# One page order by expert, units of four blocks and all sums after the last expert, in a two-layer attention and mixture-of-experts kernel

**Profiler page.** The page is one execution under the profiler, slowest core; times in us unless marked ns, Lnnn a source line. Parts: engine busy times, 40 slices in busy tenths (PEclk is TensorE's granted clock), DMA queues, the critical chain, the costliest instruction groups (busy, mean ns, idle before and its releaser), DMA issues. The chain is left out here.

```text
span 1462.1 us, 34391 instructions
## 1 busy us (share of the span) xinstructions
PE 1302.9 (89%) x11447; PEld 882.2 (60%) x11447; DVE 992.6 (68%) x2798; ACT 573.4 (39%) x1696; POOL 547.8 (37%) x721
## 2 busy tenths in 40 slices
PE   7999999999998689899899898986578989988894
PEld 4666666666666456666666666665455655655563
DVE  3766666566666457888878888876455656764796
ACT  3444455455443365666655666642011101111110
POOL 1010110101010114566555565555235545654563
PEclk9999999999998699999999999997789999998997
DMA  8532313232410001111111111113699999999975
GB/s 252 150 115 80 115 65 101 94 115 69 140 52 2 29 16 41 65 53 58 51 65 66 54 55 55 40 51 107 187 297 319 313 296 295 299 278 283 261 237 195
DMA packets 132799, 198.05 MB, mean 135 GB/s; under 512 B 24165, under 2 KB 91396, under 8 KB 130704
## 3 DMA queue, kind: packets, MB, share of 16 engines
q1 hardware_dynamic: 66672, 110.22, 24.8%
q10 hardware_dynamic: 49824, 50.96, 11.3%
q0 software_dynamic: 16128, 34.67, 7.0%
HBM read 184.59 MB, written 78.25 MB: 180 GB/s over the span
## 5 line engine op out<-in xcount | busy, mean ns | idle before, releaser
L1033 POOL DMA_INDIRECT y_d<-y,xg x208 | 208.3, 1001 | 195.2 <-DVE y L1029 162.1
L1003 ACT ACTIVATE ex<-bank 128x256 f32<-128x256 f32 x104 | 39.9, 383 | 343.2 <-PE bank L998 229.8
L987 DVE COPY ex<-bank 128x512 f32<-128x512 f32 x104 | 71.9, 691 | 118.5 <-PE bank L983 107.3
L727 POOL DMA_INDIRECT xs_d<-xw,slot_id x128 | 132.9, 1038 | 36.6 <-issue 31.2
L426 ACT ACTIVATE ex<-bank,nmC 128x256 f32<-128x256 f32 x256 | 119.6, 490 | 8.6 <-DVE nmC L420 8.1
L439 PE MATMUL bank<-ident,ex 128*128 128x128 f32 x512 | 80.8, 282 | 28.6 <-DVE pTC L445 14.4
L439 PEld LDWEIGHTS bank<-ident,ex 128*128 128x128 f32 x512 | 57.1, 142 | 75.5 <-issue 32.9
L420 DVE TENSOR_REDUCE nmC<-bank 128x2 f32<-128x512 f32 x128 | 82.0, 684 | 7.8 <-PE bank L411 7.7
L983 PE MATMUL bank<-ident,xg 128*128 128x128 f32 x416 | 73.1, 302 | 11.7 <-DMA xg<-xs_d 11.7
L1029 DVE COPY y<-bank 128x512 f32<-128x512 f32 x104 | 71.6, 688 | 13.9 <-PE bank L1023 8.0
L1666 POOL COPY recxB<-recB 128x128 f32<-128x128 f32 x32 | 8.4, 291 | 177.1 <-DVE recB L1661 177.1
(11 more groups left out here) (382 smaller groups left out, 3384.0 us busy)
## 6 DMA issues: line engine op xcount, KB each, us to landing
xs_d<-zeros ACTq DMA_DIRECT2D x16, 1768.0 KB, 7.3
pTC<-in_wexp SPq DMA_DIRECT2D x104, 256.0 KB
xg<-xs_d ACTq DMA_DIRECT2D x260, 68.0 KB
cT<-in_ctx SPq DMA_DIRECT2D x32, 512.0 KB, 3.8
wh<-in_wexp SPq DMA_DIRECT2D x52, 256.0 KB
cT<-in_wexp SPq DMA_DIRECT2D x52, 256.0 KB
kTC<-in_wexp SPq DMA_DIRECT2D x52, 256.0 KB
vvC<-in_wexp SPq DMA_DIRECT2D x52, 256.0 KB
```

The source lines that it names most:

```text
L727: pool.indirect_dma_start(out=xs_d, out_offset=bass.IndirectOffsetOnAxis(ap=slot_id[z][:, k:k + 1], axis=0), in_=xw[z][:, k, :], in_offset ...
L987: T.done("dve", dve.tensor_copy(xgT[m % HELD], bk[:, :]))
L1033: pool.indirect_dma_start(out=y_d, out_offset=bass.IndirectOffsetOnAxis(ap=who, axis=0), in_=y[:, n, g, :], in_offset=None, bounds_check=l ...
```

**Timings so far.**

| | before |
|---|---|
| median of 3 runs | 1463.1 us (1457.87 to 1465.88) |
| profiled execution | 1463.5 us, span 1462.1 us |
| mean granted TensorE clock | 0.954 |
| busy: PE, DVE, ACT, POOL | 89%, 68%, 39%, 37% |
| DMA traffic, 1030 to 1440 us | 112.89 MB |

**Reference program.**

```python
logits = x @ router_w.T + expert_bias[None, :]
probs = jax.nn.sigmoid(logits)
top_w, top_idx = jax.lax.top_k(probs, TOP_K)            # 8 of 160
top_w = top_w / (jnp.sum(top_w, axis=-1, keepdims=True) + 1e-09) * ROUTED_SCALE
h1 = jax.nn.silu(jnp.einsum('th,eih->eti', x, w_gate))  # 160 x 128 x 256
routed = jnp.einsum('eti,ehi->th', h1 * combine.T[:, :, None], w_down)
shared = jax.nn.silu(x @ w_gate_shared.T) @ w_down_shared.T
return x_in + routed + shared
```

**Change tried.**

- The pages have one order, by expert. The table is one grid of 13 turns of the 32 slots; the three epochs are gone.
- The work goes in 52 units of two doubles: `up`, Silu, `flip` and the copy behind it are done once per unit, 256 more columns at a time, and `turn` of a unit stands right before `flip` of the unit before it.
- SyncE issues per unit 8 weight loads and 2 row fetches (before: per two doubles 8 and 3). ScalarE issues 6 (before: 5), four units ahead.
- No tile is summed early. Once every result has landed, all 16 tiles of `y_d` are read, 10 summed on DVE and 6 on PE with diagonal matrices.
- The words of the weight order lie in another buffer, free once the even tiles' rows are stored.

```diff
-DEEP = SLOTS // 4
-AT_ONCE = 2
+DEEP = SLOTS // 8
 PAIRS = TOKENS * TOPK
 TURNS = -(-((PAIRS + EXPERTS * (PAGE - 1)) // PAGE) // SLOTS)
 PAGES = SLOTS * TURNS
 BLOCKS = PAGES // 2
 DOUBLES = BLOCKS // 2
-EARLY = 2
-EPOCH_KEYS = 256
-EPOCHS = ((8, 9), (4, 2), (4, 2))
+UNITS = DOUBLES // 2
+AT_SP = 2
...
-            ends_epoch = [sum(tiles for tiles, _ in EPOCHS[:n + 1]) - 1 for n in range(len(EPOCHS))]
-            mark = ones_e if j == TILES - 1 else jump if j in ends_epoch else owner
...
+            dve.wait_ge(s_rows[0], 16 * TOPK * TILES // 2)
+            by_slot = lambda v: v.rearrange("o (u k t) -> o u k t", u=DEEP, k=8)
+            unit_major = lambda v: v.rearrange("o (t u k) -> o u k t", u=DEEP, k=8)
...
-            link(dve.tensor_scalar(owners, key, PAGE_BITS, EPOCH_KEYS - 1, ALU.logical_shift_right, ALU.bitwise_and))
+            link(dve.tensor_scalar(owners, key, PAGE_BITS, None, ALU.logical_shift_right))
             link(dve.tensor_tensor(same[:, 1:], owners[:, 1:], owners[:, 0:PAGES - 1], ALU.is_equal))
-            at = 0
-            for _, turns in EPOCHS:
-                dve.tensor_copy(by_turn(table[0], at, turns)[:, :, 0:1], grid(owners, at, turns)[:, :, 0:1])
-                dve.scalar_tensor_tensor(out=by_turn(table[0], at, turns)[:, :, 1:], in0=grid(same, at, turns)[:, :, 1:], scalar=1000.0,
-                                         in1=grid(owners, at, turns)[:, :, 1:], op0=ALU.mult, op1=ALU.add)
-                for half in range(2):
-                    first, some = half * BLOCKS + at * SLOTS // 2, turns * SLOTS // 2
-                    last = dve.tensor_scalar(table[1][:, first:first + some].rearrange("o (t d) -> o d t", t=turns),
-                                             key[:, at * SLOTS:(at + turns) * SLOTS].rearrange("o (d h t) -> o d h t", h=2, t=turns)[:, :, half, :],
-                                             (1 << PAGE_BITS) - 1, None, ALU.bitwise_and)
-                at += turns
+            link(dve.scalar_tensor_tensor(out=same[:, 1:], in0=same[:, 1:], scalar=1000.0, in1=owners[:, 1:], op0=ALU.mult, op1=ALU.add))
+            own, old, at_rows = (by_slot(v) for v in (owners, same, key))
+            dve.tensor_copy(unit_major(table[0])[:, :, :, 0:1], own[:, :, :, 0:1])
+            dve.tensor_copy(unit_major(table[0])[:, :, :, 1:], old[:, :, :, 1:])
+            last = dve.tensor_scalar(unit_major(table[1]), at_rows, (1 << PAGE_BITS) - 1, None, ALU.bitwise_and)
...
+def load_numbers(nc, engine, words, m, n):
+
+    return nc.values_load_multi_w_load_instructions(words[0:1, 8 * m:8 * m + n], engines=[engine])[1]
+
+
+def load_weights(nc, a, which, m, w, s_w):
+
+    for k in range(8):
+        nc.sync.dma_start(w[m % DEEP * 8 + k], a["wexp"][bass.ds(which[k], 1)].rearrange("a p n -> (a p) n"),
+                          bounds_check="skip_entire_dma").then_inc(s_w[m % DEEP], 16)
...
-    UP, FLIP, DOWN, AHEAD, WEIGHED = 1, 3, 4, 6, 9
-    FETCHED, RESULTS, HELD = 16, 6, 4
+    FLIP, DOWN, AHEAD, WEIGHED = 1, 2, 4, 12
+    FETCHED, RESULTS, HELD = 16, 6, 2
...
+        sums = "ddp" * 5 + "p"
+        diags = [t for t in range(TILES) if sums[t] == "p"]
...
+        def rows_sp(m):
+            page = load_numbers(nc, mybir.EngineType.SP, table[1], m, 4)
+            room_for(sp, m)
+            for k in range(AT_SP):
+                fetch(sp, m, k // 2, k % 2, page[k])
 
         def load(m):
-            for n in range(m, m + AT_ONCE):
-                D.wait(sp, "pe", n - DEEP)
-            load_weights(nc, a, table, range(m, m + AT_ONCE), w, s_w)
-
-        def room_for(queue, m):
-            gone = m - FETCHED
-            if gone >= 0:
-                T.wait(queue, "pe", gone)
-                queue.wait_ge(s_y[gone % RESULTS], (gone // RESULTS + 1) * 32)
-
-        def numbers(engine, half, block, n):
-            first = half * BLOCKS + block
-            return nc.values_load_multi_w_load_instructions(table[1][0:1, first:first + n], engines=[engine])[1]
-
-        def fetch(queue, m, g, half, page):
-            queue.dma_start(xg[half * PAGE:(half + 1) * PAGE, m % FETCHED, g, :], pages[bass.ds(page, 1)].rearrange("a p n -> (a p) n"),
-                            bounds_check="skip_entire_dma").then_inc(s_g[m % FETCHED], 16)
-
-        def rows_sp(m):
-            upper = numbers(mybir.EngineType.SP, 0, 2 * m, 3)
-            room_for(sp, m)
-            for g in range(2):
-                fetch(sp, m, g, 0, upper[g])
-            room_for(sp, m + 1)
-            fetch(sp, m + 1, 0, 0, upper[2])
+            which = load_numbers(nc, mybir.EngineType.SP, table[0], m, 8)
+            D.wait(sp, "pe", 2 * (m - DEEP) + 1)
+            load_weights(nc, a, which, m, w, s_w)
 
         def rows_act(m):
-            if m % 2 == 0:
-                held["lower"] = numbers(mybir.EngineType.Activation, 1, 2 * m, 4)
-                room_for(act, m)
-                for g in range(2):
-                    fetch(act, m, g, 1, held["lower"][g])
-            else:
-                upper = numbers(mybir.EngineType.Activation, 0, 2 * m + 1, 1)
-                room_for(act, m)
-                for g in range(2):
-                    fetch(act, m, g, 1, held["lower"][2 + g])
-                fetch(act, m, 1, 0, upper[0])
+            page = load_numbers(nc, mybir.EngineType.Activation, table[1], m, 8)
+            room_for(act, m)
+            for k in range(AT_SP, 8):
+                fetch(act, m, k // 2, k % 2, page[k])
...
+            pe.wait_ge(s_g[m % (FETCHED // 2)], (m // (FETCHED // 2) + 1) * 128)
+            for d in (2 * m, 2 * m + 1):
+                bk = bank[d % 2]
+                T.wait(pe, "dve", d - 2)
+                for c in range(2):
+                    for g in range(2):
+                        last = pe.transpose(bk[:, (2 * c + g) * P:(2 * c + g + 1) * P], xg[:, d % FETCHED, g, c * P:(c + 1) * P], ident[:, :])
+                T.done("pe", last)
+                T.wait(dve, "pe", d)
+                U.wait(dve, "pe", m - HELD)
+                T.done("dve", dve.tensor_copy(xgT[d % 4], bk[:, :]))
...
-        def read_early(t):
-            if t == 0:
-                sp.wait_ge(s_wts, 1)
-                landed(sp, EARLY_DOUBLES)
-            if t >= 3:
-                sp.wait_ge(s_added, TOPK * (t - 2))
-            read(sp, t)
...
-        when_read = dict(zip((82, 84, 86, 90, 92, 94, 98, 100), range(EARLY_TILES)))
-        ADD_FROM, ADD_EACH, SPREAD_FROM = 83, 3, 78
...
-        for m in range(AHEAD):
+        for m in range(2):
             rows_act(m)
-        rows_sp(0)
-        rows_sp(2)
-        for m in range(EARLY, DOUBLES, AT_ONCE):
+        for m in range(2):
+            rows_sp(m)
+        for m in range(1, UNITS):
             load(m)
-            if m + 2 < DOUBLES:
-                rows_sp(m + 2)
-            if m in when_read:
-                read_early(when_read[m])
-        for m in range(DOUBLES + DOWN):
-            if m + AHEAD < DOUBLES:
-                rows_act(m + AHEAD)
+            if m + 1 < UNITS:
+                rows_sp(m + 1)
+        for m in range(UNITS + DOWN):
+            if m < UNITS:
+                turn(m)
+            if FLIP <= m < UNITS + FLIP:
+                flip(m - FLIP)
             if DOWN <= m:
                 down(m - DOWN)
-            if FLIP <= m < DOUBLES + FLIP:
-                flip(m - FLIP)
-            if UP <= m < DOUBLES + UP:
-                up(m - UP)
-            if m < DOUBLES:
-                turn(m)
-                weigh(2 * m)
-                weigh(2 * m + 1)
-            for n in range(ADD_EACH * (m - ADD_FROM), ADD_EACH * (m + 1 - ADD_FROM)):
-                if 0 <= n < TOPK * EARLY_TILES:
-                    add_early(n)
-            if 0 <= m - SPREAD_FROM < len(diagonals):
-                spread(m - SPREAD_FROM)
-
+            if m < UNITS:
+                up(m)
+                for n in range(min(2 * m + 2, m + AHEAD), min(2 * m + 4, m + 1 + AHEAD, UNITS)):
+                    rows_act(n)
+                for b in range(4 * m, 4 * m + 4):
+                    weigh(b)
+
+        g = [xg[:, 4 * z:4 * z + 4, :, :].rearrange("p d g n -> p (d g n)")[:, 0:TOPK * DIM] for z in range(4)]
+        g += [buf[:, 4 * z:4 * z + 4, :].rearrange("p u n -> p (u n)") for buf in (ex, pT) for z in range(2)]
+        RING = len(g)
+        g = [v.rearrange("p (k n) -> p k n", k=TOPK) for v in g]
+        s_row, used = s_w, [TURNS * 128] * DEEP + [0] * (RING - DEEP)
...
+                queue.wait_ge(s_y[n], 32 * ((DOUBLES - n - 1) // RESULTS + 1))
+        for t in range(TILES):
+            gone = t - RING
+            if gone >= 0:
+                if sums[gone] == "p":
+                    sp.wait_ge(s_mix, place[gone] + 1)
+                else:
+                    sp.wait_ge(s_sum[place[gone] % 2], (place[gone] // 2 + 1) * TOPK)
+            queue = act if t < RING and t % 2 else sp
+            if t < TILES - 1:
```

(187 more changed lines are left out.)

37 lines of the change are left out of this document (2 added, 35 removed).

**Outcome.** The edit saved 3.5% of the run time.

The kernel after takes 1413.0 us (median of 10, 1408.06 to 1419.66), the kernel before 1465.7 us beside it on the same chip. The ratio is 0.9651, 95% interval [0.9623, 0.9679]: 3.5% faster. The profiled execution has a span of 1412.6 us. The forecast of 1458 us was 45 us too high, and its range of 1440 to 1480 us misses.

The account below looks back on a forecast made before the run. SyncE's queue was taken to set the expert stage's pace, beside full DMA engines; after, TensorE, SyncE and DMA all near their limit. Terms -37 - 4 + 36 = -5 us gave 1458 us, 1440 to 1480 in 8 of 10 cases.

Parts of the forecast that it names:

- the forecast of the pace: Expert stage, last 400 us: 3.43 us a double falls to 3.05, 0.38 x 98 = 37 us less.
- TensorE's floor: Expert stage: TensorE could do a double in 2.99 us, and stands near its limit at 3.05 after the change.
- the 98 doubles counted: Expert stage: about 98 doubles past the slow start, each saving 0.38 us, 37 us in all.
- such effects of GpSimd and the drain: Expert stage: GpSimd no longer trails VectorE's early sums; about 4 us less after the coarser units' longer drain.
- What sets the pace of the kernel before: Expert stage before: SyncE's queue, 8 loads and 3 row fetches in 6.85 us per two doubles; DMA engines full beside it.
- TensorE could do a double in 2.99 us: Expert stage: TensorE's time for a double, read from the kernel before (1241.58 to 1244.57 us).
- one short group: SyncE's cycle in the expert stage: the change takes one row fetch and one short group from each.
- the loads: Expert stage: some 200 weight loads of 0.26 MB before; one order should need about 160.
- SyncE's cycle: Expert stage: 6.85 us for two doubles falls to an estimated 6.1 us per unit.
- The end: After the last result: twelve more tile reads cost 34 us, six more stores 2 us; the sums hide behind them.
- The rival: Expert stage: load bursts and ScalarE's fetches between Silus hold a double at 3.2 us; 1475 us; slower given 0.27.

**Why the prediction was wrong.**

**The main cause.** The last result lands 83.2 us earlier, where the forecast had 41 us; the end then takes back 33.7 us, much as forecast. So the miss lies in the pace of the expert stage. The whole change is 51 us, and three steps, taken in this order, add up to it. One page order with all sums at the end, in the old loop over doubles, took 15 us off the kernel before (ratio 0.9899). Moving a row fetch of every two doubles from SyncE to ScalarE took 18 more (0.9775). The units of four blocks, with the new order of the transposes and the longer lead of the rows, took the last 18 (0.9651). In another order the shares would differ. The largest single term is the page order: with the three epochs put back, the new kernel loses 45 us, and with it in the doubles the last result lands 43.9 us earlier; summing everything at the end costs 32 to 34 of that back.

**Where the forecast of the pace went wrong.** It set 3.43 us a double before against 3.05 after, 0.38 less. From the first scatter of results to the last, the kernel before took 3.54 and the kernel after 2.69, 0.86 less; over 103.5 doubles that is 88.6 us in place of 37. About 32 us of the difference lie between 2.99 and 2.69 us a double, below what the forecast held to be TensorE's floor. About 12 us lie in the 3.43, read from one cycle of SyncE (6.85 us) where the stage's mean is 7.08, 6 us between 3.05 and 2.99, and 2 in the 98 doubles counted. So TensorE's floor is the largest part of the miss and not all of it: the kernel with one page order, late sums and the row fetch moved, but still in doubles, ran at 2.99 us a double and took 1433.2 us, 25 below the forecast. In the kernel after the first scatter came 9 us later than before, and the last scatter took 2.09 us to land where it took 5.55. The forecast had 4 us in the kernel's favour for such effects of GpSimd and the drain; no run tried them by themselves.

**What sets the pace of the kernel before: right.** The forecast read SyncE's queue, with a cycle of 6.85 us for two doubles, as the limit, and full DMA engines beside it. With the bytes of every weight load halved, the kernel before takes the same time (1459.8 us, ratio 0.9989) at a DMA share of 0.74. With one of its 11 DMAs per cycle moved to ScalarE it takes 1449.0 us, 14 less. The Trainium skill says in "DMA: Bandwidth & Descriptors", section "Issuing engines are not separate DMA queues", that issuing from several engines saves only the sequencer's time to initiate a DMA, and calls that time usually small beside the DMA itself. The first half agrees: the same bytes went over the same engines. Here the time was not small, 0.34 us for a load that is not skipped and 0.48 for a row fetch, with eleven issues, skipped ones among them, in a cycle of 6.85 us.

**The step that failed: "TensorE could do a double in 2.99 us", taken to hold after the change.** The forecast put a unit at 6.1 us, with TensorE near its limit there, since two doubles took it 2 x 2.99 = 5.98. A unit takes it 5.09. For two doubles the first product took 2 x 1.02 us in two groups and takes 1.75 in one; the row transposes 2 x 0.59 and 1.02; the flips 2 x 0.37 and 0.44; the second product 2 x 1.01 and 1.88. The matmuls are as many as before, 60. So 0.89 us per unit, 46 us over 52 units, went when eight groups became four. The forecast spoke of "one short group" less on SyncE and priced none on TensorE. With one page order, all sums at the end and the row fetch moved, but doubles in place of units, TensorE is busy for 50.0 of 50 us and the kernel takes 1433.2 us. Of the 46 us the whole step returned 18; in the kernel after the other limits are close: SyncE at 5.08 us a unit, GpSimd at 5.12, the DMA engines at 0.90 to 0.95 of their time. The Trainium skill bears on this in "TensorE: Matmul & The Clock Gate", section "Step-by-step: what each phase is for": in a stream the drain of a matmul hides under the next, and one that stands alone can't hide it. The trace agrees in kind, 0.14 to 0.30 us for each group that went; whether the drain or the waits between groups cost it, no run separates. Which share belongs to the units, the neighbouring transposes and the lead was not tried either.

**A term that was mis-sized: the loads.** The 200 loads of before were read rightly from the bytes. The estimate of 160 after was too high: there are 129, so 71 go, not 40. With the epochs put back, halving the bytes of the loads won 23 us back and 22 stayed, close to 71 x 0.26 = 18.5 us of SyncE's issue: the loads pressed on both limits, and taking them away relieved both. So 45 us came from a term that the forecast had folded into its 0.38 us a double.

**SyncE's cycle: right in direction, too small.** The forecast had 6.85 us for two doubles fall to 6.1; measured are 5.08 in an undisturbed part and 5.37 over the stage. Three savings can be read from the traces: one row fetch, 0.67 us from one to the next; 71 loads skipped in place of issued, 18.5 / 52 = 0.36 us a unit; and the read of the row numbers, 0.30 us in place of 0.67, which is 19 us over the kernel. Together they are 1.4 us, and the forecast had 0.75. The third may be why units are faster than doubles where TensorE is not the limit: with three row fetches on SyncE in both, and one page order, units take 1434.4 us and doubles 1450.5. It was not tried by itself. A third row fetch on SyncE costs the new kernel 21 us, so this part of the change was worth as much as the units.

**The end: right in size.** 36 us were forecast for twelve more tile reads and six more stores after the last result, 33.7 came. It is partly luck: the reads ran faster than the 370 GB/s assumed, 421 GB/s with only stores of the output beside them, but the later ones wait for buffers that sums have to free, and SyncE waits 22.3 us for VectorE there. The sums did not all hide behind the reads.

**The rival.** The fetches of ScalarE between its Silus and bursts of loads were to hold a double at 3.2 us and the time at 1475 us. Of the bursts nothing showed: TensorE waited 1.0 us for weights from 1060 to 1340 us. Of ScalarE's part a little did: from 1100 to 1340 us TensorE waited 6.5 us for its Silus, 11 times.

**What to carry to other kernels.**

When a queue that only issues DMAs sets the pace, price each DMA by its issue, skipped ones too, and the reads of numbers into registers between them. Test it by moving one DMA to another queue and by halving the bytes: only the first should help. Take the pace of a stage from its first to its last result, not from one cycle. Where several limits lie within a few per cent of each other, a change that relieves all of them can return much more than each alone; ask of each limit where it goes, also of the engine that the change only regroups. Merging short matmul groups moves TensorE's own floor.

**What the runs showed of the hardware.**

- The issue of a DMA with its address in a register took 0.34 us with 128 partitions and 0.47 with 64, whatever the bytes (0.34 also with half the columns); skipped by its bounds check it took 0.08 and 0.14. So half of a load over half of the partitions was dearer for the queue than the whole.
- With no weight loads, row fetches or scatters in flight, reads of 1 MB tiles in 8 KB pieces, with some stores of the output, moved 421 GB/s (1370 to 1390 us of the kernel after). Among the weight loads, fetches and scatters the full engines gave 299 and 315 GB/s from 1060 to 1340 us, in the kernel before and in the new one with the epochs put back.
- SyncE's read of row numbers from SBUF into registers took 0.67 us for three numbers (the kernel before), 0.48 for two (the same with one row fetch moved) and 0.30 for four (the kernel after), medians of 39 to 49 reads. What makes four the cheapest no run shows.
- Halving the bytes of 200 loads (26.2 MB) changed the time of a kernel whose DMA engines were at 1.01 of their time by nothing that could be measured. A DMA share of 1 in a stage did not by itself mean that the bytes bound it.
